# Local attention: projections of queries, keys and values as three products of high and low parts, and a new layout of the buffers

**Trace summary.** One profiled execution on the slowest core, in us unless ns is written; L12 is line 12 of the kernel. 1 busy time (PEld: TensorE's weight loads), 2 busy tenths in 40 slices (PEclk: granted clock), 3 DMA queues, 4 the chain that ended last, 5 costly groups with the idle time before them and its releaser, 6 DMA issues. The chain is left out here.

```text
span 4366.8 us, 79557 instructions
## 1 busy us (share of the span) xinstructions
PE 3986.9 (91%) x25680; PEld 2585.1 (59%) x25680; DVE 2835.6 (65%) x6220; ACT 2387.9 (55%) x4657; POOL 1328.3 (30%) x1202
## 2 busy tenths in 40 slices
PE   5999979899989958999999999979998998999797
PEld 4676767577767733444444444357776775777575
DVE  3777745577765437777677677157776446777544
ACT  2666644466654311666666666636665435666442
POOL 2554411245441022111111121034544104545211
PEclk9999999999999986999999999999999999999899
DMA  3000010000000010000000000020000100000002
GB/s 136 1 0 0 0 47 0 14 1 0 0 7 0 0 42 3 4 3 3 3 3 3 4 2 3 21 72 1 0 0 7 40 0 14 0 0 0 7 0 77
DMA packets 43286, 56.88 MB, mean 13 GB/s; under 512 B 19824, under 2 KB 35008, under 8 KB 42304
## 3 DMA queue, kind: packets, MB, share of 16 engines
q1 hardware_dynamic: 43072, 54.16, 3.7%
HBM read 39.98 MB, written 12.59 MB: 12 GB/s over the span
## 5 line engine op out<-in xcount | busy, mean ns | idle before, releaser
L1621 DVE TENSOR_REDUCE arena<-banks 128x1 f32<-128x512 f32 (+3 forms) x1280 | 718.6, 606 | 308.6 <-PE banks L1022 156.2
L1195 ACT ACTIVATE local_space<-local_space 128x256 f32<-128x256 f32 x1024 | 599.8, 587 | 398.2 <-DVE local_space L1474 398.2
L767 PE MATMUL banks<-layer_space,local_space 128*128 128x512 f32 x1536 | 688.8, 598 | 31.9 <-DVE layer_space L1491 18.8
L1320 ACT ACTIVATE arena<-banks 128x1024 f32<-128x1024 f32 (+3 forms) x640 | 553.8, 894 | 279.4 <-PE banks L1070 145.7
L1721 POOL TENSOR_TENSOR local_space<-local_space,half_neg 128x16 f32<-128x16 f32 x128 | 374.8, 2928 | 535.2 <-ACT local_space L1195 522.5
L767 PEld LDWEIGHTS banks<-layer_space,local_space 128*128 128x128 f32 x1536 | 285.0, 192 | 348.5 <-issue 334.9
L1022 PE MATMUL banks<-arena 96*128 96x512 bf16 (+3 forms) x1280 | 426.1, 368 | 39.2 <-ACT arena L1306 19.2
L1717 POOL TENSOR_TENSOR local_space<-local_space 128x1024 f32<-128x1024 f32 x128 | 301.5, 2356 | 394.0 <-DVE local_space L1420 394.0
L1070 PE MATMUL banks<-arena 108*128 108x512 bf16 (+3 forms) x1280 | 352.2, 349 | 1.6 <-ACT arena L1320 1.2
L1534 DVE SCALAR_TENSOR_TENSOR mlp_space<-banks,layer_space,mlp_space 128x512 f32<-128x512 f32 (+1 forms) x192 | 143.8, 749 | 290.9 <-ACT mlp_space L1241 183.1
L1022 PEld LDWEIGHTS banks<-arena 96*128 96x128 bf16 x1280 | 116.4, 98 | 364.1 <-DVE arena L1621 194.1
(11 more groups left out here) (156 smaller groups left out, 7227.8 us busy)
## 6 DMA issues: line engine op xcount, KB each, us to landing
resid<-XB SPq DMA_DIRECT2D x2, 4098.0 KB, 12.4
layer_space<-in_tables SPq DMA_DIRECT2D x4, 2048.0 KB, 15.6
layer_space<-in_L_ffn_wqkv SPq DMA_DIRECT2D x4, 1536.0 KB, 11.0
XB<-resid SPq DMA_DIRECT2D x12, 512.0 KB, 7.4
layer_space<-in_L_ffn_w SPq DMA_DIRECT2D x8, 640.0 KB
arena<-in_L_attn_x SPq DMA_DIRECT2D x8, 512.0 KB, 5.0
out<-arena SPq DMA_DIRECT2D x8, 512.0 KB, 3.0
XB<-resid SPq DMA_DIRECT2D x4, 513.0 KB, 5.9
```

The lines of the kernel that those rows point to most:

```text
L767: last = mm(banks[:, c, :], hT[:, r % 2, k, :], wqkv_sb[:, k, c * INNER:(c + 1) * INNER], start=(k == 0), stop=(k == 1))
L1195: nc.scalar.activation(S[:, h, :], S[:, h, :], ACT.Exp, bias=NMX[:, h:h + 1], scale=RN[:, rn, h:h + 1], accum_out=SUM[:, h:h + 1]).then_in ...
L1320: nc.scalar.activation(PR[:, t % 2, 2 * hp:2 * hp + 2, 0:w], banks[:, 2 * hp:2 * hp + 2, 0:w], ACT.Exp, scale=CSCALE).then_inc(e_done, 1)
L1621: nc.vector.reduce_max(MXP[qb % 2][:, r * HG + h, kc:kc + 1], banks[:, bank_of(kind, it), 0:w], AX.X).then_inc(s1_max, 1)
```

**Starting point.**

| | before |
|---|---|
| time, median of 3 (lowest to highest) | 4376.72 us (4375.55 to 4378.13) |
| the profiled execution: its time, its span | 4368.59 us, 4366.8 us |
| TensorE busy over the span | 3986.9 us (91%) |
| VectorE, ScalarE, GpSimd busy | 2835.6, 2387.9, 1328.3 us |
| granted TensorE clock, share of full speed, mean | 0.966 |
| TensorE matmuls of the projection (L767) | 1536 records, busy 688.8 us |
| GpSimd power -1/2 (L1721) | 128, mean 2928 ns |
| VectorE product of 128x512 (L1419), from 200 to 585 us | mean 687 ns |

**Reference program.**

```python
def _layer(x, wqkv, qs, ksc, wo, lg, lb, w1, b1, w2, b2):
    b, n, _ = x.shape                      # 2, 2048, 256
    h = shift_token(x)                     # second half of the features: one token back
    qkv = h @ wqkv                         # 256 x 1536
    q, k, v = jnp.split(qkv, 3, axis=-1)
    q, k, v = (to_heads(q), to_heads(k), to_heads(v))     # 8 heads of 64
    q = l2norm(q) * qs
    k = l2norm(k) * ksc
    q, k = rotary_xpos(q, k)
    o = local_attention(q, k, v)           # windows of 128, each sees itself and the one before
    o = o.transpose(0, 2, 1, 3).reshape(b, n, INNER)
    x = x + o @ wo
    ...                                    # layer norm and gated MLP, 256 -> 2 x 682 -> 256
    return x
```

**Change tried.** The projected tokens and the weights are split in a high part, rounded to the one-pass format, and a low part, the rest. Each product becomes three: high by high, low by high, high by low. ScalarE makes the high part of the tokens after its copy of V, and GpSimd the low part, between the sum of the rotation and the power; before, GpSimd copied the tokens at the head of its step. The weights are split at the start of each local phase by ScalarE and VectorE, in three pieces, ahead of the table's product with the gains; TensorE no longer waits for that table. To make room, the buffers of the MLP and its split weights lie in the space that the local phases use.

```diff
+        def placed(name, at, cols):
+
+            with nc.sbuf_tensor(f"{name}_skip", [P, at], F32):
+                with nc.sbuf_tensor(name, [P, cols], F32R) as z:
+                    return z
...
         cut = Cut(local_space)
-        hT = cut.take(2 * KD * P).rearrange("p (b k n) -> p b k n", b=2, k=KD)
         T1 = cut.take(2 * INNER)
         T2 = cut.take(2 * INNER)
+        QR = cut.take(2 * INNER)
+        SQ = cut.take(2 * INNER)
         QK = cut.take(2 * INNER)
-        SQ = cut.take(2 * INNER)
-        QR = cut.take(2 * INNER)
+        hT_hi, hT_lo = (placed(f"ht_{part}", cut.at + i * 2 * KD * P, 2 * KD * P).rearrange("p (b k n) -> p b k n", b=2, k=KD)
+                        for i, part in enumerate(("hi", "lo")))
+        cut.at += 4 * KD * P
...
+        WQ_AT = LOCAL - 2 * KD * 3 * INNER
+        assert cut.at <= WQ_AT
+        wq_hi, wq_lo = (placed(f"wq_{part}", WQ_AT + i * KD * 3 * INNER, KD * 3 * INNER).rearrange("p (k n) -> p k n", k=KD)
+                        for i, part in enumerate(("hi", "lo")))
...
+        def shifted(X, t):
+
+            n = B * WIDTH - 1
+            return X[:, :, :].rearrange("p k n -> p (k n)")[:, 1:1 + KD * n].rearrange("p (k n) -> p k n", k=KD)[:, :, ds(tok(t), P)]
...
+                        if first:
+                            pe.wait_ge(wq_low, p * 3 + (c + 1))
                         for k in range(KD):
-                            last = mm(banks[:, c, :], hT[:, r % 2, k, :], wqkv_sb[:, k, c * INNER:(c + 1) * INNER],
-                                      start=(k == 0), stop=(k == 1))
+                            for i, (h, w) in enumerate(((hT_hi, wq_hi), (hT_lo, wq_hi), (hT_hi, wq_lo))):
+                                last = mm(banks[:, c, :], h[:, r % 2, k, :], w[:, k, c * INNER:(c + 1) * INNER],
+                                          start=(k == 0 and i == 0), stop=(k == 1 and i == 2))
...
-                pe.wait_ge(tab_ready, p * 3 + 3)
+                pe.wait_ge(kv_zero, p * 2 + 2)
...
+                def stage(t, b):
+                    nc.scalar.activation(hT_hi[:, b], shifted(XA, t), ACT.Copy).then_inc(h_high, 1)
+
+                act.wait_ge(attn_w, p * 16 * 9 + 16 * 9)
+                for c in range(3):
+                    cols = slice(c * INNER, (c + 1) * INNER)
+                    nc.scalar.activation(wq_hi[:, :, cols], wqkv_sb[:, :, cols], ACT.Copy).then_inc(wq_high, 1)
+                    if c == 0:
+                        stage(0, 0)
...
                         nc.scalar.activation(V[:, r, :], banks[:, 2, :], ACT.Copy).then_inc(v_saved, 1)
+                        if t0 is None or t0 + 1 < NT:
+                            stage(s + 1, (r + 1) % 2)
...
+                for c in range(3):
+                    cols = slice(c * INNER, (c + 1) * INNER)
+                    dve.wait_ge(wq_high, p * 3 + (c + 1))
+                    tt(wq_lo[:, :, cols], wqkv_sb[:, :, cols], wq_hi[:, :, cols].bitcast(F32), ALU.subtract).then_inc(wq_low, 1)
                 tt(tab.rearrange("p (w n) -> p w n", w=WPB), tab.rearrange("p (w n) -> p w n", w=WPB),
                    gains.rearrange("p s d -> p (s d)").unsqueeze(1).to_broadcast([P, WPB, 4 * LD]), ALU.mult).then_inc(tab_ready, 1)
-                dve.wait_ge(tab_ready, p * 3 + 3)
+                dve.wait_ge(tab_ready, p + 1)
...
-                def stage(t, r, far):
-
-                    if far:
-                        wait_alone(pool, qkv_ready, W(3, t - 2, 3))
-                    for k in range(KD):
-                        last = cp(hT[:, r % 2, k, :], XA[:, k, ds(tok(t) + 1 - k, P)])
-                    last.then_inc(h_staged, 1)
+                def stage(t, b):
+                    wait_alone(pool, h_high, W(1, t, 1))
+                    gt(hT_lo[:, b], shifted(XA, t), hT_hi[:, b].bitcast(F32), ALU.subtract).then_inc(h_staged, 1)
 
                 def step(s, r, a, bc, de, t0=None):
-                    if a and (t0 is None or t0 + 1 < NT):
-                        stage(s + 1, (r + 1) % 4, t0 is None or t0 >= 1)
                     if a:
                         pool.wait_ge(rot_done, W(4, s, 4))
                         if t0 != 0:
                             pool.wait_ge(qk_turned, W(2, s - 1, 2))
                         gt(QK, T1, T2, ALU.add).then_inc(qk_sum, 1)
+                        if t0 is None or t0 + 1 < NT:
+                            stage(s + 1, (r + 1) % 2)
                         pool.wait_ge(ss_done, W(2, s, 2))
                         if de:
                             pool.wait_ge(p_done, W(8, s - 2, 8))
@@ -1725,9 +1773,9 @@
                         gt(kk, kk, RN[:, r % 2, 8:16].unsqueeze(2).to_broadcast([P, LH, LD]), ALU.mult).then_inc(k_scaled, 1)
 
 
-                nc.gpsimd.memset(KT[:, 1, :, :], 0.0).then_inc(tab_ready, 1)
-                nc.gpsimd.memset(V[:, 3, :], 0.0).then_inc(tab_ready, 1)
-                stage(0, 0, False)
+                nc.gpsimd.memset(KT[:, 1, :, :], 0.0).then_inc(kv_zero, 1)
+                nc.gpsimd.memset(V[:, 3, :], 0.0).then_inc(kv_zero, 1)
+                stage(0, 0)
...
```

More of the change, by code:

```diff
@@ L170, in macaron @@
         RT = cut.take(INNER)
[L172 to L177, removed]
+        LOCAL = SPACE - SHARED_BY_LAYER
+        WQ_AT = LOCAL - 2 * KD * 3 * INNER
+        assert cut.at <= WQ_AT
+        wq_hi, wq_lo = (placed(f"wq_{part}", WQ_AT + i * KD * 3 * INNER, KD * 3 * INNER).rearrange("p (k n) -> p k n", k=KD)
+                        for i, part in enumerate(("hi", "lo")))
@@ L179, in macaron @@
+        mlp = Cut(local_space)
         XS = mlp.take(BLK)
         DSS = mlp.take(BLK)
+        DSQ = mlp.take(KD * BLK).rearrange("p (k n) -> p k n", k=KD)
+        DV = mlp.take(KD * BLK).rearrange("p (k n) -> p k n", k=KD)
+        HN0, HN = DV, DSQ
+        HN_lo = placed("hn_lo", mlp.at, 2 * KD * BLK)
+        mlp.at += 2 * KD * BLK
+        HN_hi = placed("hn_hi", mlp.at, 2 * KD * BLK)
+        mlp.at += 2 * KD * BLK
+        w2_hi, w2_lo = (placed(f"w2_{part}", mlp.at + i * NC * D, NC * D).rearrange("p (k n) -> p k n", n=D)
+                        for i, part in enumerate(("hi", "lo")))
@@ L181, in macaron @@
+        mlp.at += 2 * NC * D
         G = mlp.take(2 * BLK).rearrange("p (b n) -> p b n", b=2)
         AG = mlp.take(2 * BLK).rearrange("p (b n) -> p b n", b=2)
+        AG_hi = placed("ag_hi", mlp.at, NC * BLK).rearrange("p (c n) -> p c n", c=NC)
+        mlp.at += NC * BLK
+        AG_lo = placed("ag_lo", mlp.at, NF * BLK).rearrange("p (c n) -> p c n", c=NF)
+        mlp.at += NF * BLK
         VE = mlp.take(4)
         RS4 = mlp.take(4)
-        def parts_of(name, cols):
-            return [ctx.enter_context(nc.sbuf_tensor(f"{name}_{part}", [P, cols], F32R)) for part in ("hi", "lo")]
@@ L189, in macaron @@
[L189 to L193, removed]
+        W1_AT = LOCAL - 2 * KD * W1C
@@ L196, in macaron @@
+        assert mlp.at <= W1_AT
+        w1_hi, w1_lo = (placed(f"w1_{part}", W1_AT + i * KD * W1C, KD * W1C).rearrange("p (k n) -> p k n", k=KD)
+                        for i, part in enumerate(("hi", "lo")))
+        ctx.enter_context(nc.sbuf_tensor("local_end", [P, LOCAL], F32))
         cau = Cut(arena)
@@ L248, in macaron @@
         tab_ready = sem("tab_ready")
+        kv_zero = sem("kv_zero")
         l_mean = sem("l_mean")
@@ L257, in macaron @@
         l_out = sem("l_out")
+        wq_high = sem("wq_high")
+        wq_low = sem("wq_low")
+        h_high = sem("h_high")
         h_staged = sem("h_staged")
@@ L1199, in local @@
                     step(s, s, True, s >= 1, s >= 2, s)
-                with act.Fori(1, NT // 4) as q4:
+                with act.Fori(1, NT // 4 - 1) as q4:
                     i = 4 * q4
@@ L1203, in local @@
                         step(i + r, r, True, True, True)
+                for s in range(NT - 4, NT):
+                    step(s, s % 4, True, True, True, s)
                 step(NT, 0, False, True, True)
```

**After the run.** New time over old: 1.0038, so close to no change.

The kernel became slower: 4389.13 us (4386.65 to 4399.11, 9 runs) against 4374.20 us (4366.78 to 4378.51, 9 runs), a ratio of 1.0038 (95% interval 1.0029 to 1.0047). TensorE has less to do, and it spends what it saved waiting.

A forecast was written before the change was run, and what follows sets the result against it. Two coinciding limits were taken to bound the steps: TensorE's own work and a 14.21 us ring without the projection. Of 134 us off TensorE, 10 to 15 credited, less about 6 at phase starts: 4370 us, range 4338 to 4394.

The forecast's parts named there:

- a projection shorter by a microsecond changes no step: Local phases: the projection saves TensorE about 1.05 us a step, 134 us over 128 steps, hardly any of which counts.
- some gain of 10 to 15 us from steps with slack: Local phases: of 134 us off TensorE, 10 to 15 us credited for steps where the ring has a little slack.
- the two limits: Local-phase step: TensorE's own work and the ring coincide, with scaled keys ready 0.13 us before `turn_qk` starts.
- the ring: Local-phase loop without the projection: `turn_qk`, values, scores, VectorE's maxima and squares, GpSimd's power, key scaling, `turn_qk` again; 14.21 us.
- wait there: Ahead of `turn_qk` in a step: TensorE arrives a microsecond earlier and waits; no cost was given for it.
- the start of a phase, counted as 0 to 3 us for the table alone: Each local phase's start: three subtractions, estimated at 1.4 us each, delay the table; 0 to 3 us a phase, about 6 in all.
- The other side: Local phases: GpSimd's low part or accesses lengthen the ring 0.2 us a step, 26 us, to 4400; slower by over 0.2%: 0.23.

**Why the prediction was wrong.**

**The main cause.** Nothing was gained because the projection wasn't on the path that sets the length of a step: TensorE's busy time fell by 109.8 us, and its waits ahead of `turn_qk`, its transposes of a tile's queries and keys, grew by 102.5 us, from 58.8 to 161.3. The kernel got slower because behind the longer waits TensorE's clock fell to half, and because at the start of a phase the second projection now has to wait too. In the traces the four local phases lost 19.7 of the 20.0 us: 9.6 from the first tile's key scaling to the second's (the first step of each phase), 6.5 in four steps at half clock, 2.3 ahead of the first key scaling, about 1.3 spread over the other steps. With repeated products that put TensorE to work in these waits, and the second tile's tokens staged early, the local phases took 1796.5 us from the first to the last key scaling, against 1794.8 before and 1812.2 after. That shows the cause of these steps. The whole time came back only in part, to 4385.91 us, 1.0023 of the kernel before against 1.0038; the stretches ahead of the first key scaling had grown by 5.8 us over before, and what holds the rest is open.

**Right: a projection shorter by a microsecond changes no step.** It took 4.21 us in place of 5.15, 0.94 saved where 1.05 was forecast. The prediction had `turn_qk` start when GpSimd's scaled keys are ready, and a ring of `turn_qk`, values, scores, maxima, power and key scaling at 14.21 us, which the projection is no part of. After the change the plain steps are 14.22 us, and `turn_qk` waits 1.00 us. With a single product in place of three, the projection at 1.63 us, TensorE waited some 1.9 to 2.3 us for the keys in nearly every step, no step behind the first few of a phase was shorter than 15.3 us, and the kernel took 4629.17 us.

**Wrong: some gain of 10 to 15 us from steps with slack.** None of the steps gained. Nor were the two limits, TensorE's own work and the ring, equal, as the prediction had them: with GpSimd's power done in two halves, the keys' first, the kernel before ran its plain steps in 14.03 us, so TensorE's own work was at least 0.18 us under the ring. And the ring wasn't alone: with the power in halves the kernel after fell to about 14.03 us too, not to the 13.15 us estimated for TensorE's own work, since a second ring, through the exponentials and VectorE's copies, is 14.03 us long.

**Wrong, the step that failed: waits on TensorE were taken to be free.** The prediction let TensorE reach `turn_qk` a microsecond earlier and "wait there", at no price. In every fourth step, behind VectorE's copy of a mask, this wait grew from 1.12 to 2.16 us, and after 4 of the 28 such waits the granted clock fell from 1.00 to 0.50, 1.2 GHz, for about three microseconds; the product with the values took 3.41 instead of 1.97 us and the step 15.84 instead of 14.22 us. With 1.1 us of repeated products in those steps the waits were 1.02 to 1.06 us, no step fell, and the kernel took 4384.28 us (ratio to before 1.0014, against 1.0038). With one product in place of three the falls came in most steps, and the mean clock dropped to 0.884. The Trainium skill, "TensorE: Matmul & The Clock Gate", section "HAM oscillation — how this bites in real kernels", tells of a kernel whose TensorE waits 3 to 5 us for a DMA between short stretches of work, loses its clock and pays for it again in each round; the trace with one product agrees in the pattern, but there waits of 1.93 and 2.34 us were followed by half clock already.

**Wrong: the start of a phase, counted as 0 to 3 us for the table alone,** about 6 us in all; it cost 11.9 us over the four phases. The table is at most the smaller part: the time to the first key scaling grew by 2.3 us in all. The larger one wasn't seen: GpSimd makes the second tile's low part behind the first sum of the rotation, so the second projection no longer follows the first. In the first phase TensorE idles 6.10 us and then projects mostly at half clock, 6.64 us in place of 4.21; the first step grew from 12.6 to between 14.3 and 15.6 us over the phases. When the second tile was staged early, TensorE did project at once, but then waited 5.70 us for the first keys, where before it waited 2.05 us at full clock; it lost its clock again, and the kernel took 4389.67 us. Only with that gap filled was the first step 12.57 us again.

**The other side, as it was put,** was a longer ring through GpSimd's low part, 0.2 us a step. That didn't come: the steps grew by 0.01 to 0.02 us, so the measured 4389.13 us, near to this rival's 4400, came by another way.

**What to carry to other kernels.**

Before a shorter instruction is counted, take from the trace what the next wait of its engine is for, and follow that ring until it closes; look for a second one right under it, too. On TensorE a longer wait isn't free: see in the trace at which waits the granted clock fell, and price each new one with the work behind it at half clock. Work that moves behind a later result on another engine must be checked in the first step of the pipeline as well, where nothing hides it.

**What the runs showed of the hardware.**

A wait of about 2.16 us ahead of `turn_qk` cost the clock in 4 of 28 cases in one execution, and in 7 of 28 in the execution with the second tile staged early; the four waits of 2.05 us at the starts of the phases before did not. Waits of 5.70 and 6.10 us were followed by half clock too. Single waits of 1.00 to 1.12 us showed no fall, but two close together, about 0.6 and 1.15 us with a few products between, were followed by a step of 15.65 us in place of 14.04 in 9 of 28 cases, with a clock of 0.50 in the one that is shown above. The time goes with the mean clock: the two slowest of the nine executions after, 4399.11 and 4397.84 us, have 0.958 and 0.959, the other seven 0.962 or 0.963. In the kernel before it goes with it as well (4369.86 us at 0.966, 4381.15 at 0.962), so these waits are not the only place where the clock differs. Products that nothing needs made the kernel faster (4384.28 us), and leaving out two thirds of the projection made it 5.5% slower than it was after (4629.17 / 4389.13). GpSimd's power on 128 partitions took 2.91 us for 16 columns, 1.65 us for 8 and 1.01 us for 4, which makes, as an estimate, some 0.16 us for each column.
